# Scores in pairs: q and k as two fp32r parts on two 64-row halves of the array

## The diff under test

q and k are now split into two fp32r parts, and three products of 16 channels (high by high, low by high, high by low) are stacked on 48 partitions, 50 with the rows of the maximum. `q_stack` has even heads on partitions 0 to 49 and odd heads on 64 to 113; `k_stack` is there twice, once for each side. Each score or max matmul uses the 64 rows of its side. The code for the third part (`middle`: one ScalarE and one GpSimd instruction for each of 24 projections) is gone. The maxima are taken in the order that alternates sides. The stacks are filled by as many DMAs as before; those of k move twice the bytes. The build-time model of the order has new costs and knows the two sides.

```diff
-Q_PARTS = (0, 0, 0, 1, 1, 2)
-K_PARTS = (0, 1, 2, 0, 1, 0)
+Q_PARTS = (0, 1, 0)
+K_PARTS = (0, 0, 1)
 ROWS = len(Q_PARTS) * HD
 SHIFT_ROWS = ROWS + 2
+SIDES = 2
+SIDE = P // SIDES
+PAIRS = GH // SIDES
...
-STACK_DMA = 2500
+STACK_DMA = 4500
+LOAD = 107
+SWITCH = 95
...
+def side_of(step):
+
+    return (step[4] if step[0] == "scores" else step[3]) % SIDES
...
+    def begins(self, step):
+
+        ready = max(self.ready(step), self.issued)
+        if step[0] in ("scores", "max"):
+            at = max(ready, self.sides[side_of(step)])
+            return at if self.shape == "sides" else max(at, self.pe + SWITCH)
+        if step[0] in ("values", "fill", "maxrows"):
+            shape = "columns" if step[0] == "values" else "whole"
+            return max(ready, self.pe + (SWITCH if shape != self.shape else 0))
+        return ready
+
+    def on_pe(self, step, cost):
+
+        at = self.begins(step)
+        if step[0] in ("scores", "max"):
+            self.loaded = max(self.loaded, at - LOAD) + LOAD
+            at = max(at, self.loaded)
+            self.sides[side_of(step)] = at + cost
+            self.pe = max(self.sides)
+            self.shape = "sides"
+            self.issued = at
+        else:
+            self.pe = self.issued = at + cost
+            self.sides = [self.pe] * SIDES
+            self.shape = "columns" if step[0] == "values" else "whole"
+        return at + cost
...
-        return [("max", c, g, m, i, k) for m in range(GH) for i in range(CT) for k in range(c + 1)]
+        return [("max", c, g, SIDES * pair + side, i, k) for pair in range(PAIRS) for i in range(CT)
+                for k in range(c + 1) for side in range(SIDES)]
...
-        steps = fill("kv", c, 1) + fill("q", c, 1) + [("middle", "kv", c, 0)]
-        return steps + fill("q", c, DH)[DH:] + [("middle", "q", c, 0)] + fill("v", c, 1) + [("middle", "q", c, 1)]
+        return fill("kv", c, 1) + fill("q", c, DH) + fill("v", c, 1)
...
-        part = [sb(f"part{n}", [P, DH + 1, CHUNK], BF16) for n in range(3)]
-        rest = sb("rest", [P, DH + 1, CHUNK])
+        part = [sb(f"part{n}", [P, DH + 1, CHUNK], F32R) for n in range(2)]
         vT = sb("vT", [GROUPS * HD, CHUNK])
-        q_stack = sb("q_stack", [P, 2, HEADS, CHUNK], BF16)
-        k_stack = sb("k_stack", [P, GROUPS, S], BF16)
+        q_stack = sb("q_stack", [P, 2, HEADS // SIDES, CHUNK], F32R)
+        k_stack = sb("k_stack", [P, GROUPS, S], F32R)
+        ones = sb("ones", [2, CHUNK])
...
+                        for p in range(2):
+                            if p == 0:
+                                sp.wait_ge(s_hi, projections.at(sec, b, step))
+                            else:
+                                wait_drained(sp, sec, b, *step[1:4])
                             for r in (r for r, q in enumerate(parts) if q == p):
-                                if n < DH:
-                                    sp.dma_start(q_stack[slices(r, HD), c % 2, slices(n, HALF_HEADS), :],
-                                                 part[p][:, n, :]).then_inc(s_stack[n], DMA)
-                                else:
-                                    sp.dma_start(k_stack[slices(r, HD), :, slices(c, CHUNK)],
-                                                 part[p][P // 2:P, n, :]).then_inc(s_stack[n], DMA)
+                                for side in range(SIDES):
+                                    rows = slice(side * SIDE + r * HD, side * SIDE + (r + 1) * HD)
+                                    if n < DH:
+                                        sp.dma_start(q_stack[rows, c % 2, slices(n, HALF_HEADS // SIDES), :].bitcast(F32),
+                                                     part[p][slices(side, SIDE), n, :].bitcast(F32)).then_inc(s_stack[n], DMA)
+                                    else:
+                                        sp.dma_start(k_stack[rows, :, slices(c, CHUNK)].bitcast(F32),
+                                                     part[p][P // 2:P, n, :].bitcast(F32)).then_inc(s_stack[n], DMA)
...
-                        sp.dma_start(q_stack[ROWS:SHIFT_ROWS, c % 2, slices(g, GH), :],
-                                     neg_rows[:]).then_inc(s_negrow, DMA)
+                        for side in range(SIDES):
+                            rows = slice(side * SIDE + ROWS, side * SIDE + SHIFT_ROWS)
+                            sp.dma_start(q_stack[rows, c % 2, slices(g, PAIRS), :].bitcast(F32),
+                                         neg_rows[slices(side, 2 * PAIRS * CT), :].bitcast(F32)).then_inc(s_negrow, DMA)
...
-                    elif kind == "middle":
-                        n = column(step)
-                        pool.wait_ge(s_mid, projections.at(sec, b, fill_end(*step[1:])))
-                        nc.gpsimd.tensor_tensor(part[2][:, n, :], rest[:, n, :], part[1][:, n, :],
-                                                ALU.subtract).then_inc(s_lo, 1)
...
-                    elif kind == "middle":
-
-                        wait_drained(act, sec, b, *step[1:])
-                        n = column(step)
-                        nc.scalar.activation(part[1][:, n, :], rest[:, n, :], ACT.Copy).then_inc(s_mid, 1)
...
-                        nc.vector.tensor_tensor(rest[:, n, :], psum[:, bank, :], part[0][:, n, :],
+                        nc.vector.tensor_tensor(part[1][:, n, :], psum[:, bank, :], part[0][:, n, :].bitcast(F32),
...
+                        rows = slice(side_of(step) * SIDE, side_of(step) * SIDE + SHIFT_ROWS)
+                        nc.tensor.matmul(psum[:, SCORE_BANKS[n % RING], first:], k_stack[rows, g, slices(j)],
+                                         q_stack[rows, c % 2, PAIRS * g + h // SIDES, first:],
...
+                        rows = slice(side_of(step) * SIDE, side_of(step) * SIDE + ROWS)
                         nc.tensor.matmul(psum[:, MAX_BANKS[n % RING], 0:wide],
-                                         q_stack[0:ROWS, c % 2, GH * g + m, slices(i)],
-                                         k_stack[0:ROWS, g, k * CHUNK:k * CHUNK + wide],
+                                         q_stack[rows, c % 2, PAIRS * g + m // SIDES, slices(i)],
+                                         k_stack[rows, g, k * CHUNK:k * CHUNK + wide],
```

More of the change, by code:

```diff
@@ L107, in te_time @@
     if step[0] == "scores":
-        return columns(step[1], step[3])
+        return columns(step[1], step[3]) / SIDES
     if step[0] == "values":
@@ L127, in __init__ @@
         self.pe = self.act = self.dve = self.pool = 0.0
+        self.issued = self.loaded = 0.0
+        self.sides = [0.0] * SIDES
+        self.shape = "whole"
         self.done = {("row", 0, 0): ROW_DMA}
@@ L170, in ready @@
             return self.get("rstd", kind[2], step[1])
-        if kind == "middle":
-            return self.get("rest", step[1], step[2], step[3])
         if kind != "fill":
@@ L207, in take @@
             width = columns(c, j)
-            self.pe = max(self.pe, ready) + 0.42 * width
-            self.exps.append(self.on_act(width, self.pe))
+            self.exps.append(self.on_act(width, self.on_pe(step, 16 + 0.42 * width)))
             probs = self.act + HOP
@@ L218, in take @@
             _, c, g, j = step
-            self.pe = max(self.pe, ready) + 180 + 1.79 * columns(c, j)
+            self.on_pe(step, 1.71 * columns(c, j))
             self.done[("values", step[1:])] = self.pe
@@ L224, in take @@
             width = CHUNK if step[5] < step[1] else (step[4] + 1) * P
-            self.pe = max(self.pe, ready) + 0.42 * width
-            self.frees.append(self.on_dve(width, self.pe))
+            self.frees.append(self.on_dve(width, self.on_pe(step, 16 + 0.42 * width)))
         elif kind == "negmax":
@@ L229, in take @@
         elif kind == "maxrows":
-            self.pe = max(self.pe, ready) + 60
+            self.on_pe(step, 60)
             self.frees.append(self.on_dve(P, self.pe))
@@ L251, in take @@
                 cost = 860 if what in PIECES else 560
-            self.pe = max(self.pe, ready) + cost
+            self.on_pe(step, cost)
             if not ends(step):
@@ L261, in take @@
                 self.bank = self.on_dve(CHUNK, self.on_act(CHUNK, self.pe))
-                self.done[("rest", what, c, n)] = self.bank
+                self.done[("stack", c, n if what == "q" else DH)] = self.bank + STACK_DMA
             elif what == "v":
@@ L287, in fit @@
         first = min(q[-1][0] for q in queues if q)
-        _, _, q = min((max(model.ready(q[-1][1]), model.pe), q[-1][0], n) for n, q in enumerate(queues)
+        _, _, q = min((model.begins(q[-1][1]), q[-1][0], n) for n, q in enumerate(queues)
                       if q and q[-1][0] <= first + WINDOW)
@@ L530, in adaln_block @@
     negs = tally(steps("negmax"), 3)
-    negrows = tally(steps("maxrows"), DMA, DMA)
+    negrows = tally(steps("maxrows"), SIDES * DMA, SIDES * DMA)
     lns = tally(lambda s: last_tile(s, "ln1", "ln2"), 3)
@@ L536, in adaln_block @@
```

(64 more changed lines are left out.)

## What the kernel has to compute

```python
sa, ca, ga, sb, cb, gb = mod            # from silu(c) @ wmod; |ga|, |gb| at least 0.25
h = layernorm(x) * (1 + ca) + sa
q = (h @ wq.T).reshape(b, s, 4, 4, 16)  # 4 groups of 4 heads, 16 channels each
k = (h @ wk.T).reshape(b, s, 4, 16)
v = (h @ wv.T).reshape(b, s, 4, 16)
att = einsum('bsgmd,btgd->bgmst', q, k) / 4
att = softmax(where(causal, -inf, att))
x = x + ga * (einsum('bgmst,btgd->bsgmd', att, v).reshape(b, s, 256) @ wo.T)
h = layernorm(x) * (1 + cb) + sb
x = x + gb * (relu(h @ W1 + b1) @ W2 + b2)      # W1: 256 x 1024
```

## Baseline

| | |
|---|---|
| median of 3 runs | 1238.21 us |
| span of the profiled execution | 1236.3 us |
| PE busy | 1160.9 us (94%), 6720 matmuls |
| PE weight loads (PEld) busy | 524.6 us (42%) |
| DVE busy | 852.0 us (69%) |
| ACT busy | 767.9 us (62%) |
| POOL busy | 208.1 us (17%) |
| chain that ended last | PE 78%, ACT 8%, DVE 6%, DMA 3% |

### Its profile

The page is one execution under the profiler, slowest core; times in us unless marked ns, Lnnn a source line. Parts: engine busy times, 40 slices in busy tenths (PEclk is TensorE's granted clock), DMA queues, the critical chain, the costliest instruction groups (busy, mean ns, idle before and its releaser), DMA issues.

```text
span 1236.3 us, 19173 instructions
## 1 busy us (share of the span) xinstructions
PE 1160.9 (94%) x6720; PEld 524.6 (42%) x6720; DVE 852.0 (69%) x2251; ACT 767.9 (62%) x1583; POOL 208.1 (17%) x355
## 2 busy tenths in 40 slices
PE   5489999999999999999798899999999999999978
PEld 4133444543444433333573244454444443333357
DVE  3678877878788788840328887787877888887010
ACT  3265775478664777778415477647776556876842
POOL 3643221112010010010202423100211010110020
PEclk9598999999999999999898899999999999999999
DMA  5530040004000000000514204000130000000000
GB/s 161 114 68 2 1 66 1 18 2 60 6 1 10 10 2 1 2 1 1 104 21 120 36 2 65 1 10 9 27 39 1 10 10 1 1 2 1 2 17 17
DMA packets 32112, 31.52 MB, mean 25 GB/s; under 512 B 4368, under 2 KB 31248, under 8 KB 32016
## 3 DMA queue, kind: packets, MB, share of 16 engines
q1 hardware_dynamic: 31200, 28.72, 12.2%
q10 hardware_dynamic: 816, 1.58, 0.4%
HBM read 10.10 MB, written 4.19 MB: 12 GB/s over the span
## 4 chain that ended last, share of the span: by engine, by line
PE 78%; ACT 8%; DVE 6%; DMA 3%; issue 2%; POOL 1%; SPq 1%; DVEq 0%; ACTq 0%; POOLq 0%
PE psum L1140 20%; PE psum L1156 19%; PE psum L1120 17%; PE psum L1238 9%; ACT probs L902 4%; PE psum L1100 4%; PE psum L1102 3%; PE psum L1101 3%; PE psum L1223 2%; DMA q_stack<-part 2%; DVE scratch L985 2%; DVE row_max L981 2%; ACT xn L910 1%; ACT hT L939 1%; DMA xs<-x 1%
## 5 line engine op out<-in xcount | busy, mean ns | idle before, releaser
L902 ACT ACTIVATE probs<-psum 128x512 f32<-128x512 f32 (+3 forms) x1280 | 607.5, 538 | 348.9 <-PE psum L1120 346.8
L981 DVE TENSOR_REDUCE row_max<-psum 128x1 f32<-128x512 f32 x768 | 506.7, 686 | 87.2 <-PE psum L1156 85.0
L1156 PE MATMUL psum<-k_stack,q_stack 96*128 96x512 bf16 (+3 forms) x1280 | 405.7, 360 | 30.2 <-DMA q_stack<-part 15.9
L1120 PE MATMUL psum<-q_stack,k_stack 98*128 98x512 bf16 (+3 forms) x1280 | 387.2, 353 | 4.0 <-ACT probs L902 2.1
L1140 PE MATMUL psum<-probs,values 128*32 128x512 f32 (+3 forms) x2560 | 304.7, 548 | 2.4 <-POOL probs L864 1.3
L985 DVE CUSTOM_DVE_ANT_0 scratch<-psum,causal 128x128 bf16<-128x128 f32 (+3 forms) x512 | 242.6, 485 | 63.1 <-PE psum L1156 60.1
L864 POOL TENSOR_SCALAR_AFFINE_SELECT probs<-probs 128x256 f32<-128x256 f32 x256 | 105.0, 411 | 841.3 <-ACT probs L902 840.3
L1156 PEld LDWEIGHTS psum<-k_stack,q_stack 96*128 96x128 bf16 x1280 | 112.5, 98 | 304.0 <-DVE row_max L981 112.1
L1120 PEld LDWEIGHTS psum<-q_stack,k_stack 98*128 98x128 bf16 x1280 | 121.2, 98 | 180.4 <-ACT probs L902 104.1
L1238 PE MATMUL psum<-wdown_g,relu 128*128 128x256 f32 x512 | 125.4, 381 | 0.0
L1238 PEld LDWEIGHTS psum<-wdown_g,relu 128*128 128x128 f32 x512 | 94.8, 190 | 17.9 <-DVE ctx_tok L1072 1.7
(11 more groups left out here) (90 smaller groups left out, 635.1 us busy)
## 6 DMA issues: line engine op xcount, KB each, us to landing
q_stack<-part SPq DMA_DIRECT2D x96, 128.0 KB, 4.4
xs<-x SPq DMA_DIRECT2D x8, 512.0 KB, 5.1
out<-xs SPq DMA_DIRECT2D x16, 256.0 KB, 2.1
k_stack<-part SPq DMA_DIRECT2D x48, 64.0 KB, 2.8
wdown_g<-w_down SPq DMA_DIRECT2D x2, 1024.0 KB, 9.1
relu<-w_mod ACTq DMA_DIRECT2D x1, 1024.0 KB, 6.8
probs<-w_up SPq DMA_DIRECT2D x1, 1024.0 KB, 9.9
relu<-w_mod ACTq DMA_DIRECT2D x1, 512.0 KB, 4.1
```

The costliest lines, as they stand in the source:

```text
L902: nc.scalar.activation(probs[:, u % PROBS, h, first:], psum[:, SCORE_BANKS[n % RING], first:], ACT.Exp, scale=SCALE).then_inc(s_exp, 1)
L981: nc.vector.tensor_reduce(to, psum[:, bank, :], AX_X, ALU.max).then_inc(s_max_free, 1)
L1120: nc.tensor.matmul(psum[:, SCORE_BANKS[n % RING], first:], k_stack[0:SHIFT_ROWS, g, slices(j)], q_stack[0:SHIFT_ROWS, c % 2, GH * g + h, f ...
L1156: nc.tensor.matmul(psum[:, MAX_BANKS[n % RING], 0:wide], q_stack[0:ROWS, c % 2, GH * g + m, slices(i)], k_stack[0:ROWS, g, k * CHUNK:k * C ...
```

## On the chip

The edit cost 6.0% of the run time.

The changed kernel takes 1322.91 us (median of 4 runs, 1305.47 to 1325.32) beside 1237.89 us of the kernel before (median of 4, 1236.91 to 1241.44) on the same chip. The ratio is 1.060 with a 95% interval of 1.053 to 1.067: slower, where about 1120 us was forecast. (The ratio leaves out the two slowest runs of the changed kernel, 1325.13 and 1325.32 us; the median does not.) The profiled execution has a span of 1319.0 us, 82.7 us more than the 1236.3 us of before.

What follows compares the result with a forecast made beforehand. TensorE was taken to bound the attention stages, with VectorE's 699 us as the floor of the four large windows after the change. Gains of 106, 8 and 4 us gave 1238 - 118 = 1120 us, range 1070 to 1185.

Steps and rivals of the forecast that it cites:

- TensorE is the limit in the attention stages: Four large attention windows, 866 us together before the change: TensorE busy for 854 us, VectorE 699, ScalarE 580.
- Two matmuls on different halves run at once: Score and max matmuls: if those on different 64-row halves overlap, up to 240 of about 480 us TensorE comes back.
- A pair can't go faster than about 0.22 us because of two fp32 loads: Paired score and max matmuls: successive fp32 weight loads about 0.10 us apart, two taking as long as one 512-column matmul.
- half of the 240 us comes back: 2560 score and max matmuls, about 480 us of TensorE: about half the possible 240 us gain expected, given loads and VectorE.
- VectorE's 699 us in the four windows become the floor: Four large attention windows, 866 us together: VectorE's unchanged reductions bound them; at 92% busy about 760 us, 106 less.
- the shorter way to the stacks (some 4 us): From projection to stacks, with no third part: some 4 us less where nothing covers it.
- The 8 us of the other stages: Stages outside the four large windows, where scores are rare: some 8 us less.
- It ends slower if the halves do not overlap and the fp32r load is added to each matmul: All 2560 score and max matmuls: even 0.02 us of unhidden load each gives about 1290 us; chance of slower 0.08.

## Looking back

### Why the prediction was wrong

The forecast was 1120 us, faster by 118 us; the kernel takes 1322.91 us, 85 us more than before. The main cause is in the operands, not in the pairing: fp32r makes the weight load twice as long (205 ns in place of 98), and the few rows of each matmul (48 or 50 in place of 96 or 98) let the granted TensorE clock fall to 1.2 GHz for 303 us in place of 74. Pairing the two halves gives only a part of this back. At full clock the losses by fp32r and by changes of shape and the gain by pairs about cancel: with every distance from one matmul to the next put at the full-clock mean of its kind, the distances add up to 1173 us before and 1170 to 1178 us after (by how a matmul at the edge of a stretch is counted). What is left, and so nearly all of the 82.7 us between the profiled executions, is the lower clock. The steps, by the spans of the profiled executions:

| form of the score and max matmuls | span us | mean clock | step |
|---|---|---|---|
| kernel before: bf16, 96 or 98 rows, whole array | 1236.3 | 0.970 | |
| changed kernel, but 128 rows, whole array | 1301.3 | 0.971 | +65.0: fp32r, with the new order and DMAs |
| changed kernel, but 66 rows, whole array | 1361.7 | 0.910 | +60.4: fewer rows |
| changed kernel, but 64 rows of each half | 1282.5 | 0.939 | -79.2: pairing, at nearly the same rows |
| changed kernel: 48 or 50 rows in halves | 1319.0 | 0.885 | +36.5: fewer rows |

The last of these steps is some 20 us by the ratios to the kernel before, 1.060 and 1.044. From the other side: with bf16 parts in place of fp32r, the halves and their 48 or 50 rows kept, the kernel took 1220.16 us, 1.3% less than before. So the same change pays with the short loads of bf16 and does not with the long ones of fp32r.

Point by point:

- *TensorE is the limit in the attention stages.* Right, and it stayed so: it is busy 94% of the span after the change.
- *Two matmuls on different halves run at once.* Right. They start 0.01 us apart, and a pair follows a pair after 0.24 us where two matmuls took 0.44. The Trainium skill, page "TensorE: Matmul & The Clock Gate", Part 3, says that matmuls in different row groups run at the same time; the trace agrees.
- *A pair can't go faster than about 0.22 us because of two fp32 loads, and half of the 240 us comes back.* The bound for a pair was near, the sum was not. Only matmuls that follow another score or max matmul profit: 52 ns each on average, 2077 x 52 = 108 us. **This is the first step that failed: the ways into and out of a run of paired matmuls were priced at nothing.** In the whole array before, the next weights were loaded while the matmul ahead ran, and going from a score matmul to a projection cost 236 ns. Between a half and the whole array the next load begins late (in the median 0.33 us after the last score matmul began, where it had been 0.12 us, and on the way in 0.31 us after the matmul ahead began, where it had been 0.22 us): 403 ns out (231 times), 397 ns in (255 times), 415 ns in after a values step (228 times), against 236, 218 and 294. That is 39 + 46 + 28 = 113 us, all that the pairs gave. The three have different causes. Leaving costs 412 ns with bf16 too and 223 ns with fp32r over the whole array, so it is the change of shape. The way in after a values step costs 409 ns with fp32r over the whole array and 314 ns with bf16 in halves, so it is the long fp32r load. The way in from the whole array needs both: 299 ns with bf16 in halves, 216 ns with fp32r over the whole array.
- The Trainium skill, page "TensorE: Matmul & The Clock Gate", in "Weight-path perf modes", says that the fast weight load is used for 128 weights of a type that is not FP32. The trace fits in that bf16 loads are short (96 to 98 ns) and shows those of fp32r at 204 to 205 ns, like those of fp32; that it is this mode which makes the difference, no run here shows.
- *No word on the clock.* **This is the second step that failed, and the larger in the end.** The prediction read 0.98 to 1.00 in the four large windows and let the clock stand. Three comparisons show that the number of active rows moves it. The kernel before cut from 96 or 98 rows to 66, with the same matmuls in the same order, fell from 0.970 to 0.924 and took 39.2 us more of span (31 us by the medians). The changed kernel over 66 rows had 0.910, over 128 rows 0.971, a difference of 60.4 us. Halves of 64 rows had 0.939 against 0.885 with 48 and 50, and 36.5 us less of span. In these three, each us at 1.2 GHz cost 0.33, 0.36 and 0.25 us. By that, I estimate the 229 us that the changed kernel adds at 1.2 GHz at 57 to 82 us of its 82.7, and the sum at full clock above puts it near the upper end. Within a pair 98 rows are at work together, as many as in one matmul of before; whether the rows of a single matmul count or those of a longer stretch, no run here separates.
- *VectorE's 699 us in the four windows become the floor, and VectorE is busy for 92% of them, so 760 us, 106 less.* This was nearly the whole of the forecast gain, and **the term of the sum that failed by the two steps above**: it never came to that. In the same windows of the changed kernel VectorE is busy for 641 of 866 us, 74%, where it had been 81%; TensorE stayed the limit. Of the other terms, the shorter way to the stacks (some 4 us) is near: TensorE's idle time before the first matmuls on the filled stacks fell from 15.9 to 12.8 us. The 8 us of the other stages were not measured by themselves.
- *It ends slower if the halves do not overlap and the fp32r load is added to each matmul.* The sign and one half of the mechanism, the load that can't hide, were right; the halves do overlap, and the clock was not in it.

What is not settled: the 65.0 us between the kernel before and the changed one over 128 rows hold the new order and larger DMAs as well as fp32r; the distances between matmuls put some 52 + 26 us on the type, so little is left for the order, but the order alone was not run. And fp32r lowers the clock too (0.885 against 0.928 with bf16 in halves, same rows); that this is because the array waits for weights was not shown. The two costs are not independent, and the table's steps hold in the order in which they stand. An order with fewer changes of shape (600 us at 1.2 GHz, 1562.93 us in all) had longer distances inside the runs as well, 252 ns in place of 149, and could not price a single change.

### What to carry to other kernels

Before cutting the contraction to fit into half of the array, count the runs: with fp32r, pairing saved 52 ns for each matmul inside a run, and the ways into and out of a run cost 120 to 180 ns more each, so with runs of five nothing was left. With bf16, 50 ns saved stood against 176 ns out and 20 or 81 ns in, and the kernel came out 1.3% faster than before. Fewer rows are not free either: in a kernel that depends on a clock of 1.00, ask how many rows the new matmuls have, and look at the granted clock first when the result is known. And fewer, wider parts are to be weighed by the weight load that they bring: two bf16 parts in halves, though less exact, were faster than three in the whole array, two fp32r parts were not.

### What the hardware showed that I had not expected

- The granted clock depends on active rows, with the columns streamed unchanged: 194 us at 1.2 GHz with 66 rows and 74 us with 96 or 98, in the kernel before with its order unchanged.
- fp32r matmuls stream nearly at the rate of bf16, but the load takes 204 to 205 ns against 96, and even where it is hidden, 512-column matmuls in the whole array follow each other after 234 ns in place of 217 (medians at full clock).
- The Trainium skill ("TensorE: Matmul & The Clock Gate", Part 3, "The mechanism") says that a weight load overlaps a matmul in flight only when the row groups differ. In the traces whole-array loads do overlap whole-array matmuls: 512-column matmuls follow each other after 217 ns, with a load of 98 ns for each, and inside a run of score and max matmuls of before the load begins 0.01 us after the matmul ahead (median). It is at a change between whole array and half that it begins 0.31 to 0.33 us after.
